# A three-part transformer block on one core: quantisation by output groups, a trimmed VectorE turn, and chunked last tiles

### Which function is being tuned?

```python
def _quantize(w):
    gamma = jnp.mean(jnp.abs(w))
    return jnp.clip(jnp.round(w / (gamma + EPS)), -1.0, 1.0)
def _L0_ffn_ref(x, w1, w2, w3):           # w1, w2: 1408 x 512, w3: 512 x 1408
    hidden = jax.nn.sigmoid(x @ _quantize(w1).T) * (x @ _quantize(w2).T)
    return hidden @ _quantize(w3).T
def step(carry, xs):                      # per head, over the 512 rows
    Sk = Sk * gt[:, :, None, :] + k_t[..., :, None] * bw[:, :, None, :]
    Sv = Sv * gt[..., None] + bw[..., None] * v_t[:, :, None, :]
    a = jax.nn.softmax(jnp.einsum('bhd,bhdm->bhm', q_t, Sk) * SCALE, axis=-1)
    o_t = jnp.einsum('bhm,bhmd->bhd', a, Sv)
...
x = x + 0.5 * ffn(layernorm(x)); x = x + attention(layernorm(x)); x = x + 0.5 * ffn(layernorm(x))
```

### Which lines change?

- The first phase quantises each weight in seven groups of output tiles (1, 1, 2, 2, 2, 2 and 1 tiles). The first groups use the old pair of comparisons. For the later ones ScalarE computes the sign of weight plus threshold, and VectorE takes the minimum of that and the comparison with the threshold. TensorE, ScalarE and VectorE take up the first tiles between these steps, and the DMA loads of the other rows start sooner.
- In attention, the product that puts the diagonal into `A2` moves from VectorE to GpSimd, the copy of the first state from VectorE to ScalarE, the copy of the taps is dropped, and the keys of the last chunk are neither transposed nor scaled.
- In each feed-forward phase, the last downward tile of the last block signals after each chunk of rows, and the adds and stores go by chunk.

The diff is cut; the lists of steps in front of the attention phase change with it.

```diff
-            below = sb("below", [P, FF], BF16)
-            junk = sb("junk", [P, 3 * HID], BF16)
+            below = sb("below", [P, 2 * HID], BF16)
+            both = sb("both", [P, 4 * HID], BF16)
+            signs = [both[:, 0:2 * HID], both[:, 2 * HID:4 * HID]]
+            junk = both
...
+        cuts = [0, 1, 2, 4, 6, 8, 10, MT]
+        parts = list(zip(cuts, cuts[1:]))
+        by_sign = [(2, 2), (0, 3), (1, 3), (2, 3), (0, 4), (1, 4), (2, 4), (0, 5), (1, 5), (2, 5),
+                   (0, 6), (1, 6), (2, 6)]
+        by_compare = [(0, 0), (0, 1), (1, 0), (1, 1), (0, 2), (1, 2), (2, 0), (2, 1)]
...
+        def part_of(t, i, j):
+
+            m0, m1 = parts[j]
+            if i < 2:
+                return t[:, :].rearrange("p (k n) -> p k n", k=KT)[:, :, m0 * P:m1 * P]
+            return t[:, m0 * HID:m1 * HID]
+
+        def small_part(t, i, j):
+
+            m0, m1 = parts[j]
+            if i < 2:
+                return t[:, 0:(m1 - m0) * HID].rearrange("p (k n) -> p k n", k=KT)
+            return t[:, 0:(m1 - m0) * HID]
...
-                sp.wait_ge(quantised, 3 * KT)
-                for b in range(1, NB):
-                    load_rows(b)
+                sp.wait_ge(quantised[2], 3)
+                load_rows(1)
+                sp.wait_ge(quantised[2], 5)
+                load_rows(2)
+                for i in range(3):
+                    sp.wait_ge(quantised[i], len(parts))
+                load_rows(3)
...
-            for b in range(NB):
+            for b in range(NB - 1):
                 sp.wait_ge(out_added, C * (b + 1))
                 sp.dma_start(rows(x_out, b), x_sb[:, b * C:(b + 1) * C, :]).then_inc(stored, 16)
+            for c in range(C):
+                sp.wait_ge(out_added, C * (NB - 1) + c + 1)
+                sp.dma_start(rows(x_out, NB - 1)[:, c, :], x_sb[:, (NB - 1) * C + c, :]).then_inc(stored, 16)
...
+            def sign(at):
+
+                i, j = by_sign[at]
+                act.wait_ge(thr_step, 4 * i + 4)
+                if at >= 2:
+                    was, part = by_sign[at - 2]
+                    act.wait_ge(quantised[was], part + 1)
+                nc.scalar.activation(small_part(signs[at % 2], i, j), part_of(raw[i], i, j), ACT.Sign,
+                                     bias=thr[:, i:i + 1]).then_inc(signed, 1)
...
+                for i in range(2):
                     for k in range(KT):
+                        absolutes(i, k)
+                absolutes(2, 0)
+                sigmoid(0, 0)
+                absolutes(2, 1)
+                sigmoid(0, 1)
+                absolutes(2, 2)
+                absolutes(2, 3)
+                sign(0)
+                sigmoid(0, 2)
+                sign(1)
+                sign(2)
+                sigmoid(0, 3)
+                sign(3)
...
-            def quantise(i, k):
-
-                piece = slice(k * FF, (k + 1) * FF)
-                dve.wait_ge(quantised, KT * i + k)
-                nc.vector.tensor_scalar(below[:, :], raw[i][:, piece], nthr[:, i:i + 1], None,
-                                        ALU.is_lt).then_inc(below_ready, 1)
-                dve.wait_ge(below_ready, KT * i + k + 1)
-                nc.vector.scalar_tensor_tensor(wq[i][:, piece], raw[i][:, piece], thr[:, i:i + 1],
-                                               below[:, :], ALU.is_gt, ALU.subtract).then_inc(quantised, 1)
+            def quantise(i, j):
+
+                if (i, j) in by_sign:
+                    at = by_sign.index((i, j))
+                    dve.wait_ge(signed, at + 1)
+                    nc.vector.scalar_tensor_tensor(part_of(wq[i], i, j), part_of(raw[i], i, j), thr[:, i:i + 1],
+                                                   small_part(signs[at % 2], i, j), ALU.is_gt,
+                                                   ALU.min).then_inc(quantised[i], 1)
+                else:
+                    at = by_compare.index((i, j))
+                    if at > 0:
+                        was, part = by_compare[at - 1]
+                        dve.wait_ge(quantised[was], part + 1)
+                    nc.vector.tensor_scalar(small_part(below, i, j), part_of(raw[i], i, j), nthr[:, i:i + 1], None,
+                                            ALU.is_lt).then_inc(below_ready, 1)
+                    dve.wait_ge(below_ready, at + 1)
+                    nc.vector.scalar_tensor_tensor(part_of(wq[i], i, j), part_of(raw[i], i, j), thr[:, i:i + 1],
+                                                   small_part(below, i, j), ALU.is_gt,
+                                                   ALU.subtract).then_inc(quantised[i], 1)
...
-                dve.wait_ge(down_done, MT * (b + 1))
+                if b < NB - 1:
+                    dve.wait_ge(down_done, MT * (b + 1))
                 for c in range(C):
+                    if b == NB - 1:
+                        dve.wait_ge(last_down, c + 1)
...
-                for i in range(2):
-                    threshold(i)
-                    for k in range(KT):
-                        quantise(i, k)
-                threshold(2)
-                quantise(2, 0)
+                threshold(0)
+                quantise(0, 0)
+                quantise(0, 1)
+                threshold(1)
+                quantise(1, 0)
+                quantise(1, 1)
+                quantise(0, 2)
+                quantise(1, 2)
             for b in range(NB):
                 for m in range(MT):
                     hidden(b, m)
-                    if first and b == 0 and 1 <= m < KT:
-                        quantise(2, m)
+                    if first and b == 0 and m == 0:
+                        threshold(2)
+                        quantise(2, 0)
+                    if first and b == 0 and m == 1:
+                        quantise(2, 1)
+                        quantise(2, 2)
+                    if first and b == 0 and m in (2, 4, 6, 8):
+                        quantise(0, m // 2 + 2)
+                        quantise(1, m // 2 + 2)
+                    if first and b == 0 and m in (3, 5, 7, 9):
+                        quantise(2, m // 2 + 2)
...
+                if first and b == 0 and m in cuts:
+                    pe.wait_ge(quantised[which], cuts.index(m) + 1)
                 for k in range(KT):
-                    if first and b == 0 and m == 0:
-                        pe.wait_ge(quantised, KT * which + k + 1)
...
-                last.then_inc(down_done, 1)
+                    if b == NB - 1 and m == MT - 1:
+                        last.then_inc(last_down, 1)
+                if not (b == NB - 1 and m == MT - 1):
+                    last.then_inc(down_done, 1)
...
-                total(2)
                 up_half(0, 0, 1)
                 up_half(0, 1, 1)
+                total(2)
             for b in range(NB):
                 for m in range(MT):
                     if not (first and b == 0 and m < 2):
                         up_tile(b, m)
                         if first and b == 0 and m == 2:
                             down_tile(0, 0)
-                        if m > 0:
+                        elif first and b == 0 and m == 3:
+                            down_tile(0, 1)
+                            down_tile(0, 2)
+                        elif m > 0:
...
                 if late:
+                    pool.wait_ge(dve_late, after(DVE_LATE, "dg3", u))
+                    tt(chunks(A2), ident[:, :].rearrange("p (o n) -> p o n", o=1).to_broadcast([P, C, P]),
+                       dg[:, :].rearrange("p (c o) -> p c o", o=1).to_broadcast([P, C, P])).then_inc(pool_late, 1)
                     pool.wait_ge(act_late, after(ACT_LATE, "aT", u))
                     decay_rows(2, pool_late)
...
                     nc.scalar.activation(acc[x][:, :], bank[x][:, :], ACT.Copy,
-                                         scale=tap[:, at:at + 1]).then_inc(act_early, 1)
+                                         scale=per_head[:, n % NH, at:at + 1]).then_inc(act_early, 1)
...
                     nc.scalar.activation(level_one(s), level_one(bank["s0"]), ACT.Copy).then_inc(act_early, 1)
+                    act.wait_ge(pe_early, after(PE_EARLY, "U0", n))
+                    nc.scalar.activation(state[:, BLOCK[1] - 1, :], bank["U0"][:, 0:2 * P],
+                                         ACT.Copy).then_inc(act_early, 1)
...
-                if early:
-                    dve.wait_ge(act_late, after(ACT_LATE, "sg", u))
-                    nc.vector.tensor_scalar(tap[:, :], per_head[:, n % NH, :], 1.0, None,
-                                            ALU.mult).then_inc(dve_early, 1)
...
-                    dve.wait_ge(dve_late, after(DVE_LATE, "dg3", u))
-                    tt(chunks(A2), eye, own_rows(dg)).then_inc(dve_late, 1)
...
-                    tt(kv[:, :, 0:P], chunks(bank["kT"]), by_step).then_inc(dve_early, 1)
+                    tt(kv[:, 0:C - 1, 0:P], chunks(bank["kT"])[:, 0:C - 1, :],
```

(72 more changed lines are left out.)

15 lines of the change are left out of this document (2 added, 13 removed).

### What does the profiler show before the change?

How to read it: one execution, slowest core, us unless ns; L and a number is a source line. 1 busy time by engine, 2 the same in 40 slices (tenths; PEclk the granted TensorE clock), 3 DMA queues, 4 the chain that set the end, 5 groups by cost and what they waited for, 6 DMA issues and landing times. The chain is left out here.

```text
span 2868.2 us, 43620 instructions
## 1 busy us (share of the span) xinstructions
PE 2793.1 (97%) x13894; PEld 1949.9 (68%) x13894; DVE 2292.6 (80%) x5964; ACT 1626.4 (57%) x3682; POOL 1362.1 (47%) x2058
## 2 busy tenths in 40 slices
PE   6999899999999999999999999999999999999998
PEld 4888566666666666666666666666666666666887
DVE  7554488999996999999869989998799989984543
ACT  3111477767666767666756766666666666660110
POOL 0000466666664666556646656665465666560000
PEclk9999999999999999999999999999999999999999
DMA  4300311111111121111111211111112111105000
GB/s 172 144 15 15 109 38 34 38 49 34 50 34 58 49 67 34 49 35 49 34 59 48 67 35 49 34 49 34 59 49 68 34 49 37 49 28 194 15 15 30
DMA packets 90835, 151.06 MB, mean 53 GB/s; under 512 B 9200, under 2 KB 30832, under 8 KB 90096
## 3 DMA queue, kind: packets, MB, share of 16 engines
q1 hardware_dynamic: 90608, 148.29, 16.2%
HBM read 127.02 MB, written 21.23 MB: 52 GB/s over the span
## 5 line engine op out<-in xcount | busy, mean ns | idle before, releaser
L751 POOL TENSOR_TENSOR s<-s,tmp 128x256 f32<-128x256 f32 (+1 forms) x448 | 366.6, 818 | 300.3 <-DVE tmp L1043 281.9
L751 POOL TENSOR_TENSOR Y<-aT,D 128x256 f32<-128x256 f32 x384 | 280.3, 751 | 458.9 <-ACT aT L961 458.9
L751 POOL TENSOR_TENSOR X<-S,D 128x256 f32<-128x256 f32 x384 | 275.8, 718 | 116.5 <-ACT S L912 90.0
L1427 PEld LDWEIGHTS ps<-Y,S 128*128 128x128 f32 x1536 | 221.0, 191 | 150.7 <-issue 117.7
L223 ACT ACTIVATE sig<-up_ps 128x512 f32<-128x512 f32 x88 | 52.7, 599 | 450.0 <-PE up_ps L373 450.0
L373 PE MATMUL up_ps<-h_hi,wq 128*128 128x512 f32 x704 | 284.6, 404 | 10.6 <-DVE wq L284 8.2
L373 PE MATMUL up_ps<-h_lo,wq 128*128 128x512 f32 x704 | 280.6, 399 | 0.0
L1415 PEld LDWEIGHTS ps<-AM,XT 128*128 128x128 f32 x1536 | 215.8, 191 | 90.4 <-issue 71.7
L1383 PE MATMUL ps<-hT,slot_k 128*128 128x512 f32 x512 | 265.4, 605 | 1.3 <-ACT beta L884 1.3
L1383 PE MATMUL ps<-hT,slot_v 128*128 128x512 f32 x512 | 261.8, 594 | 0.6 <-DVE acc_w L1084 0.6
L1383 PE MATMUL ps<-hT,slot_q 128*128 128x512 f32 x512 | 261.1, 592 | 0.0
(11 more groups left out here) (194 smaller groups left out, 6940.2 us busy)
## 6 DMA issues: line engine op xcount, KB each, us to landing
slot_k<-in_wk_dram SPq DMA_DIRECT2D x64, 256.0 KB, 2.6
slot_w<-in_ww_dram SPq DMA_DIRECT2D x64, 256.0 KB, 2.6
slot_q<-in_wq_dram SPq DMA_DIRECT2D x64, 256.0 KB, 2.7
slot_v<-in_wv_dram SPq DMA_DIRECT2D x64, 256.0 KB, 2.7
wo<-in_wo_dram SPq DMA_DIRECT2D x60, 256.0 KB, 3.4
wq_dram<-wq SPq DMA_DIRECT2D x3, 2816.0 KB, 23.3
raw<-in_w_dram SPq DMA_DIRECT2D x8, 704.0 KB, 11.3
x_sb<-in_x_dram SPq DMA_DIRECT2D x4, 1024.0 KB, 6.8
```

What stands on the lines that cost most here:

```text
L751: return nc.gpsimd.tensor_tensor(out, in0, in1, op)
L1427: last = nc.tensor.matmul(pair_columns(bank[f"a2_{l}"], i), ck_(S[l], i), odd_targets(aT, i) if l == 1 else pair_columns(Y[l], i), start=T ...
```

### What were the times without the change?

| | |
|---|---|
| median of 3 runs | 2869.72 us (2868.31 to 2873.51) |
| profiled execution | 2869.87 us, span 2868.2 us |
| TensorE matmul | 2793.1 us, 97% |
| TensorE weight load | 1949.9 us, 68% |
| VectorE | 2292.6 us, 80% |
| ScalarE | 1626.4 us, 57% |
| GpSimd | 1362.1 us, 47% |
| mean granted TensorE clock | 0.994 |

### Did it help?

The edit saved 1.0% of the run time.

The changed kernel took 2840.09 us (median of 4 runs, 2839.23 to 2842.96) against 2869.64 us: ratio 0.990, 95% interval 0.9887 to 0.9912, 29.6 us less. Over all the runs of this study the medians are 2841.3 us (12 runs, 2837.2 to 2845.3) and 2869.5 us (58 runs, 2865.7 to 2873.5), 28.2 us apart.

What follows compares the result with a forecast made beforehand. The prediction took TensorE to bound nearly all of the kernel, waiting only at phase edges. Its terms, -9.5 (start), -7.0 (transposes) and -4.5 us (phase ends), summed to -21 us: 2849 us, between 2841 and 2859 us.

Steps and rivals of the forecast that it cites:

- the three sources: Whole kernel: start -9.5 us, attention's key transposes -7.0 us, the two phase ends -4.5 us.
- The start: First phase's start: tile 2 begins near 35 us instead of 46.74 us, 12 us gained less about 2.5 us: -9.5 us.
- a lower clock after TensorE's wait for the third weight's sum: Start: the gap before tile 2 lowers TensorE's clock, costing about 2.5 us of the 12 us gained.
- The feared table loads: Start: table loads between absolutes, signs and sigmoids could eat 4 us; not in the sum.
- Attention's transposes: Attention: one of four key transposes goes, 0.11 us in each of 64 turns: -7.0 us.
- The trimmed VectorE turn: Attention: VectorE's relief is off the path, worth 0.
- The forecast product on GpSimd: Attention: the diagonal product costs GpSimd about 1.5 us but delays the decayed rows by 0.6 us only, inside their slack.
- the 48 us of the rival: Attention: later GpSimd work makes TensorE wait half of 1.5 us in 64 turns, giving 2897 us; slower had chance 0.03.
- The two phase ends: Feed-forward phase ends: by chunks, one 0.62 us add and one quarter store remain: -1.3 us first, -3.2 us last.

### Why was the prediction wrong?

The kernel became 29.6 us faster (2869.64 to 2840.09 us). The forecast was 21 us, a time of 2849 us and a range from 2841 us, which the result missed by 0.9 us; the median over 12 runs of the changed kernel, 2841.3 us, lies just inside. So the miss of the range is within the scatter, but the sum is not: 28.2 us over all runs against 21. The direction and the three sources were right; two terms were too small, and the clock at other places was not in the sum at all.

**The start: forecast -9.5 us, fixed part -12.5 us. This is the main cause of the outcome and the largest miss of a term.** Quantising by output groups frees TensorE from waiting for whole weights: from its first upward matmul to the third hidden tile it needs 11.2 us in all four traces of kernels with the whole change or all but its trimmed turn, and 23.7 and 23.9 us in the two traces before. Counted from the kernel's begin, as the forecast did, the tile comes 13.3 us earlier in the first pair of traces (33.42 instead of 46.74 us). The step that failed was to charge 2.5 us for a lower clock after TensorE's wait for the third weight's sum, and to put the end of that wait near 34 us and the third tile near 35 us. The wait is 1.27 us long (0.73 and 0.61 us in two further traces), the sum's matmul begins at 33.18 us and the tile at 33.42 us, and the matmuls behind it follow at 0.23 us, the pace of the full clock. The feared table loads, 4 us, don't exist: behind the first sigmoid's load of 1.28 us, which the kernel before has too, absolutes, signs and sigmoids alternate without another. The first upward matmul also came 0.2 to 0.8 us earlier in the traces after.

**Attention's transposes: forecast -7.0 us, measured -6.8 us.** Fifteen turns take 514.3 us instead of 515.9 us, 0.107 us for each transpose; 64 turns give 6.8 us. With the shorter transposes alone the kernel took 2859.27 us against 2869.15 us.

**The trimmed VectorE turn: forecast 0, measured 0.** Alone it gave 2871.35 us (ratio 1.0003, 0.9993 to 1.0013), and the changed kernel without it took 2839.17 us against 2842.15 us with it on the same chip, a difference inside the scatter. The forecast's ground, that TensorE's matmuls follow each other without a gap inside a turn, holds in the trace before from the sixth turn on, but for the turns in which a block begins and one wait of 0.34 us; in the first five turns TensorE waits 8.2 us for ScalarE's `u_v` and 2.0 us for VectorE's `As`. The wait for `As` is 0.9 us after the change, with the trims and without them, so 64 us less of VectorE bought nothing. The forecast product on GpSimd, 1.5 us, lasts 1.04 us, and the 48 us of the rival (TensorE waiting for the later decayed rows) never appeared, because it ran in GpSimd's idle time of about 6 us. Only in the last turn, which nothing overlaps, do the decayed rows reach TensorE 0.5 us later (1.55 us behind the first output matmuls instead of 1.05 us).

**The two phase ends: forecast -1.3 and -3.2 us, measured -3.5 and -3.4 us in the first pair of traces; over three traces of the changed kernel the first end gives -2.5 to -3.5 us.** The last end was right. At the first end (from the first phase's last matmul to attention's first) only the adds were counted, 1.3 us, and with the last block stored in one piece the adds alone do bring 1.3 us (10.84 to 9.50 us). The missing part of the step is the queue: the block's 1 MB store stood before the attention phase's small weights, and TensorE waited 2.99 us for them. With quarter stores it waits 1.05 us; with one store put back into the changed kernel, 3.65 us, and there the small loads land one after the other behind the store, the last of them, 0.5 KB, 3.8 us after its issue instead of 2.8 us. The Trainium skill, "DMA: Bandwidth & Descriptors", section "Queues, rings and completion order", says that each DMA engine consumes the descriptors of a ring in ring order. By that rule loads wait behind a store of the same queue, and the trace agrees: the store landed at 284.87 us and the loads from 285.72 to 287.46 us, in the order of their issue.

**Not in the sum: the clock at other places.** The fixed parts make 12.5 + 6.8 + 3.0 (the mean over three traces of the changed kernel) + 3.4 = 25.7 us, and about 0.5 us for the earlier first matmul: 26.2 us. The first pair of traces shows 30.6 us. Of the difference, 3.4 us are two attention edges (turns in which a new block of rows begins) where the kernel before ran eight more matmuls at the lower clock (53.81 us against 52.00 us each, of which 0.11 us is the transpose), and a second trace of that same kernel has all its edges at 50.41 us. Another 1.2 us is attention's first turn, from its gate (the projection of its decays) to the next: 31.10 us in the first trace of the changed kernel, 32.55 and 32.53 us in its other two, 32.45 and 32.54 us before, where 0.11 us is again the transpose. So 4.6 us of the first comparison are chance. Over 58 and 12 runs the medians differ by 28.2 us, 2 us more than the fixed parts. A lasting effect of the quarter stores is the likeliest source: from attention's first matmul to its first gate the six traced executions with the store in one piece need 24.0 us on average and the seven with quarter stores 21.2 us, 2.8 us less, with more matmuls at the lower clock behind the longer wait. With one trace for most kernels that is likely and not shown.

**The parts don't add up exactly.** Alone they gave 7.7 (start), 9.9 (transposes), -2.2 (VectorE turn) and 7.5 us (ends) by medians, 22.9 us together against 28.2 us. The start is the one that fell short (in its trace the third tile begins at 33.13 us instead of 46.74 us, 13.6 us earlier, but the median fell by 7.7 us). In its profiled execution 4.5 us more than in the first trace before were spent at the lower clock ahead of attention's first gate, and 2.7 us more at the start of the third phase. That its other runs lost time in the same places was not tried, and the cause of that shortfall stays open.

### What carries over to other kernels?

When one engine is busy from end to end, count its instructions and look at the few places where it has none: here three quarters of the fixed gain lie in the first 34 us and in the two phase ends, and 64 us of relief for VectorE were worth nothing. At a boundary follow the DMA queue as well as the engines, since a last store in pieces also lets the next phase's small loads land earlier (TensorE's wait for them was 1.05 us instead of 3.65 us). Before a difference of 2 or 3 us between two traces is explained by the change, take a second trace of the same kernel.

### What did the hardware show that was not expected?

TensorE's clock at the same place differs from one execution to the next. Behind the same 2.05 us wait, eight matmuls of 512 columns took 5.40 us in one execution of the kernel before and 3.70 us in the next; the granted clock of the 60 us around was 0.94 and 1.00. The first gate projection of attention came 21.31 us or 25.33 us after the first low-rank matmul, and the first stretch of the third phase is 2.7 us longer in some traces (256.0 us in four of the thirteen, 253.1 to 254.3 us in the others, from its first upward matmul to its last matmul). A fall to the lower of the two levels (1.2 of 2.4 GHz) costs 1.7 us at an edge and 2.7 us in that stretch. Such falls make up the differences between the traces of one kernel; that they make up the 8 us between all its runs is likely, but only the traced ones show it. The Trainium skill, "TensorE: Matmul & The Clock Gate", section "What's actually happening", says that the activity window behind the clock is free-running and doesn't reset when a kernel starts. By that rule the same wait can be followed by slow matmuls in one execution and not in another, and the two traces of the unchanged kernel agree.

TensorE's wait for the third sum in the changed kernel's start lasts 1.27, 0.73 and 0.61 us in its three traces and did not lower the clock in any: the third tile begins 11.2 us after the first upward matmul in each. A wait of 0.31 us before an edge's key projections was followed by slow matmuls in several traces. So the length of the last wait alone doesn't tell whether the clock falls.
